# Second layer of a graph network: items one at a time on TensorE and VectorE, ScalarE without loops, and input rows shared between ScalarE and VectorE

## The edit

In the second layer VectorE and TensorE loop over single items, 245 turns, each with a word of its own from a table `iw` that replaces the third row of `words`. VectorE builds the one-hots of item k + 3 in turn k, into four slots instead of five. ScalarE runs `finish2` for all tiles as straight code. In the front, VectorE writes `xb` for three tiles of every seven (21 of 49), and SyncE's loads of weights stand between the stores of the table instead of behind them.

```diff
+NS2 = 4
+AHEAD = NS2 - 1
+NORM_DVE = (0, 2, 4)
...
+        def item2(e, k):
+            w = e.value_load(iw[0:1, bass.ds(k, 1)], min_val=0, max_val=(1 << 15) - 1)
+            return within(e, w & 63, TILES - 1), within(e, (w >> 6) & 1, 1), w >> 7
...
@@ SyncE @@
-            for a, b in loads:
-                e.dma_start(a[:] if not isinstance(a, bass.AP) else a, b).then_inc(d_w, 16)
+                    if g > 1 and loads:
+                        to, of = loads.pop(0)
+                        e.dma_start(to[:] if not isinstance(to, bass.AP) else to, of).then_inc(d_w, 16)
...
@@ VectorE, front @@
             for g in range(TILES // GROUP):
+                for i in range(g * GROUP, (g + 1) * GROUP):
+                    u = i % GROUP
+                    if u in NORM_DVE:
+                        if g:
+                            e.wait_ge(pe_norm, i - GROUP + 1)
+                            free(i)
+                        e.tensor_scalar(xb[:, u, :], res[:, i, :], mv[:, i, 0:1], rstd[:, i:i + 1], ALU.subtract, ALU.mult
+                                        ).then_inc(v_xn, 1)
                 if g + 1 < TILES // GROUP:
                     moments(g + 1)
...
@@ VectorE, tables @@
-            for n, (first, nu) in enumerate(((0, ITEMS_A), (ITEMS_A * TILES, ITEMS_B), (0, ITEMS_2))):
+            for n, (first, nu) in enumerate(((0, ITEMS_A), (ITEMS_A * TILES, ITEMS_B))):
...
+            span = slice(0, ITEMS + AHEAD)
+            step(e.tensor_scalar(iwf, tv[0:1, AHEAD:ITEMS + 2 * AHEAD], float(SUPER - 1), 128.0, ALU.min, ALU.mult))
+            step(e.scalar_tensor_tensor(iwf, lastf[:, span], 64.0, iwf, ALU.mult, ALU.add))
+            step(e.tensor_tensor(iwf, iwf, tf[0:1, span], ALU.add))
+            step(e.tensor_copy(iw[:, span], iwf))
...
@@ VectorE, second layer @@
-            def turn2(i):
-                items = body_items(e, i, 2, ITEMS_2, 0)
-                one_hots(items, 1)
-                for k, t, c, last in items:
-                    with e.If(last == 1):
-                        finish2(t, k + ITEMS)
-            with e.Fori(0, SPLIT_AT) as i:
-                turn2(i)
+            def one_hot2(k, c, slot):
+                VI.done(e.scalar_tensor_tensor(
+                    S[:, slot, :, :].rearrange("p a j m -> p (a j) m"), dst[:, c].unsqueeze(2).to_broadcast([P, SC, P]),
+                    tv[:, k], iota16[:].unsqueeze(1).to_broadcast([P, SC, P]), ALU.subtract, ALU.is_equal), "S")
+
+            def step2(k):
+                t, last, c = item2(e, k)
+                e.wait_ge(PI.sem, k + (PI.credit + ITEMS))
+                one_hot2(bass.ds(k + AHEAD, 1), bass.ds(within(e, c, SUPER - 1) * SC, SC),
+                         bass.ds(within(e, (k + AHEAD) & (NS2 - 1), NS2 - 1), 1))
+                with e.If(last == 1):
+                    finish2(t, k + ITEMS)
...
+            with e.Fori(0, SPLIT_AT * ITEMS_2) as k:
+                step2(k)
...
-            with e.Fori(SPLIT_AT, TILES) as i:
-                turn2(i)
+            with e.Fori(SPLIT_AT * ITEMS_2, ITEMS) as k:
+                step2(k)
...
@@ ScalarE, front @@
-                e.activation(xb[:, u, :], res[:, i, :], ACT.Identity, scale=rstd[:, i:i + 1], bias=shift[:, i:i + 1]).then_inc(a_xn, 1)
+                if u not in NORM_DVE:
+                    e.activation(xb[:, u, :], res[:, i, :], ACT.Identity, scale=rstd[:, i:i + 1], bias=shift[:, i:i + 1]).then_inc(a_xn, 1)
...
@@ ScalarE, second layer @@
-            with e.Fori(0, TILES) as i:
-                for k, t, c, last in body_items(e, i, 2, ITEMS_2, 0):
-                    with e.If(last == 1):
-                        finish2(t)
-            for t in range(TILES, TILES + 3):
+            for t in range(TILES + 3):
                 finish2(t)
...
@@ TensorE, second layer @@
-            with e.Fori(0, TILES) as i:
-                items_of(body_items(e, i, 2, ITEMS_2, 0), range(ITEMS_2), 1, finish2)
+            with e.Fori(0, ITEMS) as k:
+                t, last, _c = item2(e, k)
+                add_item((k, within(e, (k - t) & 255, SUPER - 1)), bass.ds(within(e, k & (NS2 - 1), NS2 - 1), 1), 1)
+                with e.If(last == 1):
+                    finish2(t)
```

More of the change, by code:

```diff
@@ L125, in build @@
         srcx = dsti
-        words = sb("words", [1, 3, TILES], I32)
+        words = sb("words", [1, 2, TILES], I32)
         free_words = sb("free_words", [1, TILES], I32)
@@ L215, in build @@
         ii, ik, it = sb("ii", [P, P + 3], I32), sb("ik", [P, 2 * P], I32), sb("it", [P, TILES], I32)
+        iw = ik[0:1, :]
         iof, ikf, itf = sb("iof", [P, P + 3]), sb("ikf", [P, 2 * P]), sb("itf", [P, TILES])
@@ L222, in build @@
         tlf, tf = ab[:, 768:768 + SUPER], ab[:, 1024:1024 + 2 * P]
+        iwf = ab[0:1, 0:ITEMS + AHEAD]
         fw, lastf = ab[0:1, 512 + SUPER:512 + SUPER + TILES], ab[0:1, 1280:1280 + 2 * P]
@@ L271, in build @@
         v_var, a_sd, v_scale = sem("v_var"), sem("a_sd"), sem("v_scale")
-        a_xn, a_hi, v_low, p_low, pe_norm, a_xnT, v_xnT = (sem(n) for n in ("a_xn", "a_hi", "v_low", "p_low", "pe_norm", "a_xnT", "v_xnT"))
+        a_xn, v_xn, a_hi, v_low, p_low, pe_norm, a_xnT, v_xnT = (sem(n) for n in ("a_xn", "v_xn", "a_hi", "v_low", "p_low", "pe_norm", "a_xnT", "v_xnT"))
         VI = Line(sem("v_item"), ["S"])
@@ L397, in landed, with normed_by @@
                          + sum(len(chunks(n)) for n in range(c % RING, c + 1, RING)))
+        def normed_by(i, engine):
+            return sum((n % GROUP in NORM_DVE) == (engine == "DVE") for n in range(i + 1))
         block = ctx.enter_context(nc.Block())
@@ L444, in _ @@
                     e.dma_start(xh_d[at, :].rearrange("(t p) c -> p t c", p=P), xhl[:, a:b, :]).then_inc(d_xst[n], 16)
-            for a, b in loads:
-                e.dma_start(a[:] if not isinstance(a, bass.AP) else a, b).then_inc(d_w, 16)
+                    if g > 1 and loads:
+                        to, of = loads.pop(0)
+                        e.dma_start(to[:] if not isinstance(to, bass.AP) else to, of).then_inc(d_w, 16)
+            assert not loads
             for a, b in loads2:
@@ L483, in _ @@
                     e.wait_ge(a_hi, i + 1)
+                    if u in NORM_DVE:
+                        e.wait_ge(v_xn, normed_by(i, "DVE"))
                     e.tensor_tensor(xhl[:, u, C:2 * C], xb[:, u, :], xhl[:, u, 0:C], ALU.subtract).then_inc(p_low, 1)
@@ L588, in moments, with free @@
                 e.scalar_tensor_tensor(shift[:, of], mv[:, of, 0], -1.0, rstd[:, of], ALU.mult, ALU.mult).then_inc(v_scale, 1)
+            def free(i):
+                g, u = divmod(i, GROUP)
+                if u in LOW_POOL:
+                    e.wait_ge(p_low, (g - 1) * len(LOW_POOL) + LOW_POOL.index(u) + 1)
+                else:
+                    e.wait_ge(v_low, (g - 1) * (GROUP - len(LOW_POOL)) + u - len(LOW_POOL) + 1)
             moments(0)
             for g in range(TILES // GROUP):
+                for i in range(g * GROUP, (g + 1) * GROUP):
+                    u = i % GROUP
+                    if u in NORM_DVE:
+                        if g:
[3 more added lines that the diff above has]
+                                        ).then_inc(v_xn, 1)
                 if g + 1 < TILES // GROUP:
@@ L823, in finish2 @@
                 part(e, t, 3, logits)
-            def turn2(i):
-                items = body_items(e, i, 2, ITEMS_2, 0)
-                one_hots(items, 1)
-                for k, t, c, last in items:
-                    with e.If(last == 1):
-                        finish2(t, k + ITEMS)
-            with e.Fori(0, SPLIT_AT) as i:
-                turn2(i)
+            def one_hot2(k, c, slot):
[9 more added lines that the diff above has]
+                    finish2(t, k + ITEMS)
+            e.wait_ge(PI.sem, PI.credit + ITEMS)
+            for k in range(AHEAD):
+                c = within(e, (k - e.value_load(iw[0:1, k:k + 1], min_val=0, max_val=(1 << 15) - 1) & 63) & 255, SUPER - 1)
+                one_hot2(slice(k, k + 1), bass.ds(c * SC, SC), slice(k, k + 1))
+            with e.Fori(0, SPLIT_AT * ITEMS_2) as k:
+                step2(k)
             e.wait_ge(d_fbd, 16)
@@ L1137, in hid @@
                     AG2.wait(e, "g1", t)
-                    hold(e, "Activation")
                     e.dma_start(hx_d[bass.ds(t * P, P), 0:HID], Hb).then_inc(d_sth, 16)
@@ L1171, in _ @@
             for i in range(TILES):
-                e.wait_ge(a_xn, i + 1)
+                if i % GROUP in NORM_DVE:
+                    e.wait_ge(v_xn, normed_by(i, "DVE"))
+                else:
+                    e.wait_ge(a_xn, normed_by(i, "ACT"))
                 if i >= 4:
@@ L1191, in add_item @@
             def add_item(item, u, layer):
-                k, t, c, last = item
+                k, c = item
                 slot = within(e, c & (RING - 1), RING - 1)
+                one_hot = S[:, u, :, :].rearrange("p a j m -> p (a j) m")
```

(7 more changed lines are left out.)

## What the kernel has to compute

```python
def _sage_conv(x, src, dst, Wl, bl, Wr):
    msg = x[src]
    agg = jax.ops.segment_sum(msg, dst, num_segments=N_NODES)
    cnt = jax.ops.segment_sum(jnp.ones((src.shape[0],), dtype=x.dtype), dst, num_segments=N_NODES)
    mean = agg / jnp.maximum(cnt, 1.0)[:, None]
    return mean @ Wl.T + bl + x @ Wr.T
...
xn = _layernorm(x, axis=-1)
h = jax.nn.relu(_sage_conv(xn, src, dst, W1l, b1, W1r))
x = x + _sage_conv(h, src, dst, W2l, b2, W2r) + mix(xn)
xf = _layernorm(x, axis=-1)
H = jax.nn.gelu(xf @ W1 + b1, approximate=False)
probs = jax.nn.softmax((H @ Wg + bg) / TEMP, axis=-1)
assign = jnp.argmax(probs, axis=-1)
x = x + probs[assign] * (H @ Wd[assign] + bd[assign])
```

## Baseline

| | |
|---|---|
| median of 3 runs | 2717.73 us (2710.34 to 2717.75) |
| profiled execution, its own time | 2718.66 us |
| its span in the profile | 2716.8 us |
| busy: TensorE, its weight loads | 2082.7 us (77%), 1207.6 us (44%) |
| busy: VectorE, ScalarE, GpSimd | 1132.4 us (42%), 553.9 us (20%), 1656.7 us (61%) |
| gathers of the second layer (L505, `hh_d`) | 782, 961 ns each |
| first gather of the second layer | at 1199.12 us |
| TensorE busy, 1260 to 1400 us | 54.02 us, granted clock 0.50 |
| TensorE busy, 1800 to 2000 us | 172.04 us, granted clock 0.91 |

### Its profile

The page is one execution under the profiler, slowest core; times in us unless marked ns, Lnnn a source line. Parts: engine busy times, 40 slices in busy tenths (PEclk is TensorE's granted clock), DMA queues, the critical chain, the costliest instruction groups (busy, mean ns, idle before and its releaser), DMA issues.

```text
span 2716.8 us, 53405 instructions
## 1 busy us (share of the span) xinstructions
PE 2082.7 (77%) x9589; PEld 1207.6 (44%) x9590; DVE 1132.4 (42%) x3222; ACT 553.9 (20%) x1269; POOL 1656.7 (61%) x1721
## 2 busy tenths in 40 slices
PE   3566778878888888863444676888889889959998
PEld 1334445545555555540111233444444444448886
DVE  5422233356777767752121232333444343352222
ACT  6423343412222222210000011111111112201110
POOL 2677777767777656637777676766656555114442
PEclk9988899989999989985555778788988999869999
DMA  5533344444444434323434343444444434215552
GB/s 178 160 116 115 115 121 123 122 121 127 124 122 123 122 100 118 115 62 102 120 106 125 110 133 120 143 123 143 133 133 124 134 119 128 71 50 188 169 163 74
DMA packets 154315, 332.55 MB, mean 122 GB/s; under 512 B 34181, under 2 KB 88423, under 8 KB 154245
## 3 DMA queue, kind: packets, MB, share of 16 engines
q0 software_dynamic: 85824, 248.21, 31.4%
q10 hardware_dynamic: 42630, 58.35, 6.2%
q1 hardware_dynamic: 25794, 25.32, 3.0%
HBM read 273.97 MB, written 58.72 MB: 122 GB/s over the span
## 4 chain that ended last, share of the span: by engine, by line
PE 55%; issue 13%; POOL 12%; DMA 8%; DVE 4%; ACT 2%; DVEq 2%; ACTq 1%; POOLq 1%; SPq 1%
PE bank L389 21%; PE bank L1201 13%; POOL G L505 12%; PE bank L1395 7%; DMA G<-hh_d,edges 3%; DMA G<-xh_d,edges 2%; PE bank L1383 2%; PE bank L1336 2%; PE bank L1207 2%; DMA mbuf<-qT_d 2%; PE bank L1302 2%; PE bank L1223 1%; PE bank L1227 1%; PE bank L1281 1%; DVE S L637 1%
## 5 line engine op out<-in xcount | busy, mean ns | idle before, releaser
L505 POOL DMA_INDIRECT G<-hh_d,edges x782 | 751.4, 961 | 417.4 <-issue 220.0
L505 POOL DMA_INDIRECT G<-xh_d,edges x782 | 769.6, 984 | 313.6 <-issue 225.2
L1201 PE MATMUL bank<-G,S 128*128 x1960 | 634.4, 454 | 305.7 <-SPq L452 228.4
L637 DVE SCALAR_TENSOR_TENSOR S<-edges,tv,iota 128x512 f16<-128x512 f16 x490 | 344.1, 748 | 414.9 <-PE bank L1201 260.7
L1201 PEld LDWEIGHTS bank<-G,S 128*128 128x128 f16 x1960 | 212.7, 109 | 625.8 <-issue 492.9
L1199 PE MATMUL bank<-ones,S 128*128 128x1 f16 x980 | 168.7, 172 | 103.0 <-SPq L452 96.3
L389 PE MATMUL bank<-fw,x1T 128*128 128x512 f32 x392 | 199.8, 633 | 0.0
L1199 PEld LDWEIGHTS bank<-ones,S 128*128 128x128 f16 x980 | 96.2, 98 | 126.8 <-issue 115.3
L519 POOL DMA_INDIRECT out_dram<-G,node_s x56 | 57.0, 1018 | 144.6 <-DVE G L948 141.9
L644 DVE TENSOR_SCALAR lo<-bank,RC 128x256 f32<-128x256 f32 x98 | 47.3, 483 | 219.9 <-PE bank L1201 218.2
L389 PEld LDWEIGHTS bank<-fw,x1T 128*128 128x128 f32 x392 | 67.8, 193 | 136.1 <-issue 136.1
(11 more groups left out here) (216 smaller groups left out, 2957.1 us busy)
## 6 DMA issues: line engine op xcount, KB each, us to landing
hx_d<-mbuf ACTq DMA_DIRECT2D x49, 512.0 KB
G<-xh_d,edges POOLq DMA_INDIRECT x782
G<-hh_d,edges POOLq DMA_INDIRECT x782
big<-in_fwd_dram SPq DMA_DIRECT2D x8, 1024.0 KB
qT_d<-abuf ACTq DMA_DIRECT2D x49, 128.0 KB
hh_d<-HL ACTq DMA_DIRECT2D x49, 128.0 KB
mbuf<-qT_d ACTq DMA_DIRECT2D x49, 128.0 KB
hx_d<-res ACTq DMA_DIRECT2D x49, 128.0 KB
```

Of the source, the lines that this page charges most:

```text
L505: e.indirect_dma_start(G[:, r, n % SC, :], None, table, bass.IndirectOffsetOnAxis(ap=srcx[:, n:n + 1], axis=0)).then_inc(d_g[r], 16)
L637: VI.done(e.scalar_tensor_tensor(S[:, u, :, :], dst[:, bass.ds(c * SC, SC)].unsqueeze(2).to_broadcast([P, SC, P]), tv[:, bass.ds(k, 1)], i ...
L1201: ins = e.matmul(AGG[:], S[:, u, j, :], G[:, bass.ds(slot, 1), j, :].rearrange("p a c -> p (a c)"), start=False, stop=False, skip_group_ch ...
```

## Measured

New time over old: 1.064, so slower.

The changed kernel takes 2887.61 us (median of 8 runs, 2884.4 to 2897.31) against 2715.99 us before (8 runs); the ratio is 1.064, 95% interval 1.0624 to 1.0656. It is slower by 171.6 us; 2695 us was forecast. The profiled execution took 2889.96 us, its span is 2888.1 us.

What follows compares the result with a forecast made beforehand. One core's stages in series were taken to set the end, the change acting in two. From 2717.7 us, 18 us saved in the second layer and 5 us in the front gave 2695 us, range 2655 to 2735.

Steps and rivals of the forecast that it cites:

- where TensorE sets the pace: Second layer: GpSimd's gathers set the pace until about 1700 us, 5.0 us per 512 edges; then TensorE until 2320 us.
- 0.2 us for each of about 140 late items, 28 us in all: Second layer after 1700 us: TensorE's loading, decoding and branching for every item returns 28 us, at an estimated 0.2 us each.
- the forecast's two cases: Second layer, TensorE's single-item loop: 0.2 us per late item gives 2695 us, 0.6 us gives about 2745 us.
- the dear one: Second layer: TensorE's single-item loop costs 0.6 us per late item, 84 us back against 57 saved; slower was given 0.24.
- The 6 us that the gathers were to take back: Second layer after 1700 us: gathers, nearly as slow as TensorE there, take back perhaps 6 us of the saving.
- one-hots three ahead remove nearly all of the 52.2 us: Second layer, 1700 to 2320 us: three one-hots ahead cover about 2.75 us of TensorE's items, removing nearly all 52.2 us of waits.
- 5 us from the front: Front: 21 of 49 copies leave ScalarE, 12.5 us; VectorE takes them, 8.8 us, becoming nearly as loaded; 5 us saved.

## Review

### Why the prediction was wrong

**The main cause.** In the second layer TensorE now loads a word into a register for each of 245 items, where it loaded one for every five, and jumps back after each (245 turns of its loop instead of 49). Its instruction stream then brings an item only every 3.0 us, while the four matmuls of an item take 1.03 us at 2.4 GHz. With TensorE's loop alone put back to bodies of five, the kernel took 2724.2 us instead of 2887.6: 163 of the 172 us lost are this loop. A load for each item inside bodies of five brought back 116 us of them (2839.9 us); loads that nothing used, put beside one word for five items, did the same (2851.2 us). The jumps make up the other 48 us: with the same loads, 49, 123 and 245 turns gave 2839.9, 2854.6 and 2887.6 us.

**Step: where TensorE sets the pace.** It was said that to about 1700 us the gathers set the pace and then TensorE. Right: the first copy of logits came 6.4 us later, the seventh, at 1684.8 us before, 11.4 us, and the last 168.5 us. With both loops of the second layer as before the first copy was 5.5 us late too. So the extra instructions cost next to nothing where a gathered superchunk comes only every 5.0 us.

**Step: 0.2 us for each of about 140 late items, 28 us in all.** This term, the price of TensorE's own loads, decoding and branches, failed, and it decided the sign. The kernel after ran 583 item matmuls, 146 items, from 1700 to 2560 us; 163 us over them is 1.1 us an item. The estimate was taken from a gap of 0.35 us after three items that stood right behind a tile's finish. There the instruction stream is ahead, because the 10 us of the finish's matmuls give it time, and the items run at the matmuls' pace. The kernel before shows the stream's own pace elsewhere, in its timeline (TensorE):

```profile
2278.91 1.03 PE L1201 MATMUL bank<-G,S 128*128 x4
2281.97 1.03 PE L1201 MATMUL bank<-G,S 128*128 x4 [2.03 <-DVE S L637]
2283.53 1.89 PE L1201 MATMUL bank<-G,S 128*128 x4 [0.52 <-DVE S L637]
```

Inside a body the next item starts 1.56 us later; across the head of a body, with a load and a jump, 3.06 us later. Not all of this is TensorE's own: by the trace its instruction stood 1.1 us for one-hots there, as the row says. From one item's wait for one-hots to the next, with the time stood for one-hots and for gathered rows taken off, it is 2.90 us at the 21 heads after 1700 us with no finish between, and 1.55 us inside bodies (medians). The difference, 1.35 us, was the price of a turn that could be read before the change. It now falls due at every item: 3.0 us apart. Of the forecast's two cases, 0.2 and 0.6 us an item, even the dear one (2745 us) was too cheap. The 6 us that the gathers were to take back never fell due: GpSimd waited for TensorE in 253.9 of 790 us, where it was 128.1 of 620.

**Step: one-hots three ahead remove nearly all of the 52.2 us for which TensorE waits.** The waits so named did fall, from 50.7 to 12.5 us between two runs that both had TensorE's bodies of five, with VectorE's one-hots at the head of the body and then three ahead. But TensorE's "issue" rose from 0.9 to 40.6 us, and the time did not fall (2722.4 and 2724.2 us). Two things lie behind this. First, only part of what was named was a wait: with the one-hots at the head, TensorE's instruction that waits for them stood for 32.1 us in all, at 25 items after 1700 us, and the rest was TensorE's own load and decoding at the same place. Removing one of two holds that run side by side saves only what it is longer by. Second, the change has a cost that the forecast lacked: TensorE takes the slot of the one-hots from a register, and its items inside a body stand 1.84 us apart instead of 1.54 (medians). The gain is plain at the seven heads that directly follow a tile's finish: from the last item of one tile to the first of the next it is 11.91 us instead of 14.56. At the 21 others gain and cost cancel (3.18 and 3.19 us), and inside bodies there is only the cost. That the sums come out even is a coincidence.

**Step: 5 us from the front.** The copies moved at the sizes forecast (12.5 us off ScalarE, 9.1 us onto VectorE, at 492 ns each instead of the 420 ns estimated), but the first gather started at 85.78 instead of 85.50 us. The front and ScalarE's straight code alone, with both loops of the second layer as before, took 2722.4 us against 2717.6: nothing saved. What paces the front instead was not tried.

**What the clock adds.** Between 1800 and 2200 us TensorE's granted clock fell from 0.91 to 0.75, after its matmuls had come to stand apart; with its loop put back it was 0.95. The slower matmuls of items inside the turns cost nothing (3.0 us apart at either level), but the finish behind them bears it: eight transposes took 1.91 us at 2122 us against 1.09 us at 2114 us in the kernel before. How much of the 163 us this is was not separated from the loads and turns that bring it about. An estimate: from the first transpose of a finish to the next item's first matmul TensorE took 10.81 us on average with its loop put back and 11.41 us in the kernel after, which over 38 finishes makes 23 us; other waits in the finish are in it too.

The Trainium skill, "DMA: Bandwidth & Descriptors", section "Latency and other measured facts", gives `tensor_load` a floor of about 600 ns and says that the compiler unrolls by four to amortize it. The records of such loads here are shorter, 0.30 us at the median of 245 and 0.295 us at the least; the page does not say where its word lies. Only with the register instructions around it does a load come to 0.7 to 0.8 us more between items inside a body (2.51 to 2.68 us against 1.81 to 1.85).

The Trainium skill, "Advanced Engine Details and Errata", section "Control Flow Timing", gives about 51 ns for a branch and 108 ns for a compare and branch. The compare-and-branch of TensorE's loop in the kernel after lasted 0.208 us at the median of 245. A further turn, which holds this and its counter's instructions, cost 0.20 to 0.27 us on average and 0.35 us where TensorE sets the pace. The measured times are above the page's.

### What to carry to other kernels

A loop on an engine that sets the pace has a price per turn in its instruction stream; read it from the distance between starts of the same work across the loop's head, at a place where no backlog hides it, take off what another engine's work held there, and multiply it by the new number of turns before making the loop finer. Keep one word load for several items; a finer loop belongs on an engine with time to spare (VectorE's 245 turns were still in the run of 2724.2 us). Count what a new way of addressing costs too: a slot from a register took 0.3 us an item. A wait's name tells what came last, not what would remain: look for the second engine that is held at the same place, and check a name against the program's order and against the records of the waiting engine's own register instructions.

### What the hardware showed that was not expected

A word load into a register on TensorE, with the register instructions around it, holds its instruction stream for 0.7 to 0.8 us, even if nothing uses the word (2724.2 to 2851.2 us for 245 of them, many of them hidden in the stretch that the gathers pace); the load's own record is 0.30 us of it.

The distance between items does not follow the granted clock: 3.04 us behind matmuls of 1.03 us, 3.01 us behind matmuls of 1.89 us. So the load does not always stand until the matmuls ahead of it are done: the one at 2118.57 us in the kernel after lasted 0.30 us, inside the 1.89 us of the matmuls from 2117.11 us. It can take longer: in the kernel before, the seven loads after 1700 us that come one item after a tile's finish lasted 0.83 to 1.47 us. What held them was not tried.

Taking the slot of an operand from a register instead of a fixed number cost TensorE 0.3 us for an item's four matmuls (1.84 against 1.54 us from item to item, both with bodies of five).
